# Values behind the feature sums, prologue copies on VectorE, and an earlier last gate root

## The edit

In the prologue, four copies that ScalarE made between the feature activations of sequence 0 go to VectorE, as does the copy of sequence 1's transposed rows; the values of sequence 1 go ahead of the queries of sequence 0, and the warm-up transposes are laid out anew. VectorE masks the sums of sequence 0 before its query features. In the loop, the values of the next sequence go behind the sums. GpSimd makes the last gate root two scatters sooner.

```diff
             scatter_y(1)
-            scatter_rows(48, 52)
+            scatter_rows(48, 50)
             root_norm(SEQS - 1)
+            scatter_rows(50, 52)
...
             transpose_x(0)
-            keep_warm(6, B[0])
+            keep_warm(4, B[0])
             key_rows(0)
             query_rows(0)
             values(0)
-            keep_warm(2, B[0])
             keys(0)
...
             nc.tensor.matmul(B[7][:, 0:E], wp_raw[:, :], simT[:, :], start=True, stop=True).then_inc(s_gfold, 1)
-            keep_warm(8, B[5])
+            keep_warm(6, B[5])
+            values(1)
+            keep_warm(6, B[5])
             queries(0)
-            values(1)
+            keep_warm(6, B[5])
             sums(0)
...
                     rank(q)
+                sums(s)
                 if s + 1 < SEQS:
                     values(s + 1)
-                sums(s)
...
             exps(0, 1)
-            act.wait_ge(s_cols_ps, 1)
-            nc.scalar.activation(simT[:, :], B[6][:, P:P + E], ACT.Copy).then_inc(s_cols, 1)
-            take_x(1)
             exps(0, 2)
-            nc.scalar.activation(w1_sb[:, :, F:CW], B[6][:, P + E:P + E + E * CH].rearrange("p (e c) -> p e c", e=E),
-                                 ACT.Copy).then_inc(s_b1_cols, 1)
-            nc.scalar.activation(gate_w[:, 0:D], B[6][:, 0:D], ACT.Copy).then_inc(s_gw, 1)
-            act.wait_ge(s_gfold, 1)
-            nc.scalar.activation(gate_w[:, D:GW], B[7][:, 0:E], ACT.Copy).then_inc(s_gw, 1)
             exps(0, 3)
...
             nc.vector.tensor_reduce(bo_mean[:, 0:1], bo[:, :], AX.X, ALU.add).then_inc(s_bo, 1)
+            dve.wait_ge(s_cols_ps, 1)
+            nc.vector.tensor_copy(simT[:, :], B[6][:, P:P + E]).then_inc(s_cols, 1)
+            nc.vector.tensor_copy(gate_w[:, 0:D], B[6][:, 0:D]).then_inc(s_gw, 1)
+            nc.vector.tensor_copy(w1_sb[:, :, F:CW], B[6][:, P + E:P + E + E * CH].rearrange("p (e c) -> p e c", e=E))\
+                .then_inc(s_b1_cols, 1)
+            dve.wait_ge(s_xT, 2)
+            nc.vector.tensor_copy(xT[:, 1, :], B[4]).then_inc(s_xT_sb, 1)
             features(0, 0)
...
             features(0, 1)
+            dve.wait_ge(s_gfold, 1)
+            nc.vector.tensor_copy(gate_w[:, D:GW], B[7][:, 0:E]).then_inc(s_gw, 1)
...
+            dve.wait_ge(s_mask4, 1)
+            mask_sums(0)
             features(0, 2)
+            features(0, 3)
             dve.wait_ge(s_bo, 9)
...
-            dve.wait_ge(s_mask4, 1)
-            mask_sums(0)
-            features(0, 3)
```

## The computation

```python
q, k, v = split(x @ w_qkv)                       # 16 heads of 8
q_proj = elu1(einsum('bhnd,hdf->bhnf', q, proj_matrix))
k_proj = elu1(einsum('bhnd,hdf->bhnf', k, proj_matrix))
kv = einsum('bhnf,bhnd->bhfd', k_proj, v)
attn = einsum('bhnf,bhfd->bhnd', q_proj, kv) / (q_proj . k_proj.sum(n) + 1e-8)
x = layernorm(x + attn @ w_out + b_out)
proj = x @ Wp.T
gate = l2norm(proj) @ l2norm(sim_matrix).T / temperature
comb = softmax over the two largest gates, scattered to 8 experts
x = layernorm(x + sum_e comb_e * (gelu(x @ W1_e + b1_e) @ W2_e + b2_e))
```

## Where the time went without the edit

| | |
|---|---|
| median of three | 300.09 us (300.0 to 301.72) |
| profiled execution, its time and span | 299.75 us, 298.0 us |
| TensorE (PE) busy | 273.0 us, 92% |
| VectorE (DVE) busy | 196.6 us, 66% |
| ScalarE (ACT) busy | 195.3 us, 66% |
| GpSimd (POOL) busy | 175.0 us, 59% |
| the chain that ended last, by engine | PE 79%, DVE 9%, issue 3% |

### One profiled run, no edit

One profiled execution on the slowest core, in us unless ns is written; L12 is line 12 of the kernel. 1 busy time (PEld: TensorE's weight loads), 2 busy tenths in 40 slices (PEclk: granted clock), 3 DMA queues, 4 the chain that ended last, 5 costly groups with the idle time before them and its releaser, 6 DMA issues.

```text
span 298.0 us, 9585 instructions
## 1 busy us (share of the span) xinstructions
PE 273.0 (92%) x2926; PEld 235.7 (79%) x2926; DVE 196.6 (66%) x760; ACT 195.3 (66%) x523; POOL 175.0 (59%) x204
## 2 busy tenths in 40 slices
PE   6698999999999989979998999999999999999950
PEld 5574758576776757659897999999999999999940
DVE  2444568686868897887646665555454788988641
ACT  2747787878787878764574556655555667778432
POOL 3400111758585865878677777777776556677720
PEclk9959999999999999999999999999999999999977
DMA  5991001121101010234311232444424544443241
GB/s 147 334 293 53 35 4 37 39 65 39 64 29 38 31 37 21 75 82 109 89 63 39 91 94 74 114 113 112 109 72 141 157 134 146 160 134 117 84 141 36
DMA packets 23559, 27.97 MB, mean 94 GB/s; under 512 B 4250, under 2 KB 16584, under 8 KB 23510
## 3 DMA queue, kind: packets, MB, share of 16 engines
q1 hardware_dynamic: 19190, 18.82, 22.3%
q0 software_dynamic: 4320, 8.53, 8.1%
HBM read 16.17 MB, written 11.62 MB: 93 GB/s over the span
## 4 chain that ended last, share of the span: by engine, by line
PE 79%; DVE 9%; issue 3%; DMA 2%; ACT 2%; POOL 2%; DVEq 1%; SPq 0%; ACTq 0%; POOLq 0%
PE pair L739 20%; PE pair L756 10%; PE bank L756 9%; PE bank L580 4%; PE pair L566 3%; PE bank L617 3%; PE bank L627 3%; PE bank L533 3%; PE bank L635 3%; PE pair L542 3%; PE pair L559 3%; PE bank L608 2%; PE bank L656 2%; DVE inv_den L976 2%; PE pair L729 2%
## 5 line engine op out<-in xcount | busy, mean ns | idle before, releaser
L910 ACT ACTIVATE h<-pair,w_t 128x128 f32<-128x128 f32 x284 | 81.0, 368 | 53.1 <-PE pair L739 50.6
L429 POOL DMA_INDIRECT expert_rows<-y_sb,xt x71 | 71.3, 1004 | 32.3 <-issue 16.8
L418 POOL DMA_INDIRECT routed_rows<-x,slot_of x64 | 70.3, 1098 | 23.3 <-issue 16.2
L739 PE MATMUL pair<-xtT,w_t 128*128 128x128 f32 x568 | 76.0, 277 | 0.9 <-DVE w_t L1243 0.8
L739 PEld LDWEIGHTS pair<-xtT,w_t 128*128 128x128 f32 x568 | 69.0, 192 | 2.6 <-DVE w_t L1243 2.2
L1243 DVE COPY w_t<-w_sb 128x516 f32 x71 | 32.6, 460 | 22.4 <-issue 21.5
L828 ACT ACTIVATE expo<-pair 128x1024 f32<-128x1024 f32 x32 | 32.8, 1026 | 12.3 <-PE pair L566 8.2
L756 PE MATMUL pair<-w_sb,h 128*128 x288 | 38.1, 275 | 0.4 <-ACT h L910 0.4
L756 PE MATMUL bank<-w_sb,h 128*128 x280 | 37.1, 275 | 0.0
L756 PEld LDWEIGHTS pair<-w_sb,h 128*128 128x128 f32 x288 | 35.0, 192 | 0.6 <-issue 0.6
L756 PEld LDWEIGHTS bank<-w_sb,h 128*128 128x128 f32 x280 | 34.1, 192 | 0.0
(11 more groups left out here) (204 smaller groups left out, 446.5 us busy)
## 6 DMA issues: line engine op xcount, KB each, us to landing
xt<-routed_rows SPq DMA_DIRECT2D x71, 66.0 KB, 1.9
yb<-expert_rows SPq DMA_DIRECT2D x7, 512.0 KB
x_tok<-in_L_attn_x_dram SPq DMA_DIRECT2D x8, 256.0 KB, 2.7
w_sb<-in_L_ffn_W_dram SPq DMA_DIRECT2D x1, 2048.0 KB, 9.4
out_dram<-z SPq DMA_DIRECT2D x7, 256.0 KB, 2.5
expert_rows<-y_sb,xt POOLq DMA_INDIRECT x71, 2.4
routed_rows<-x,slot_of POOLq DMA_INDIRECT x64
routed_rows<-pad_rows SPq DMA_DIRECT2D x8, 66.0 KB
```

The costliest lines, as they stand in the source:

```text
L418: pool.indirect_dma_start(out=xs_dram, out_offset=bass.IndirectOffsetOnAxis(ap=slot_of[:, s, t, k:k + 1], axis=0), in_=x2[:, s * T + t, :] ...
L429: pool.indirect_dma_start(out=y_dram, out_offset=bass.IndirectOffsetOnAxis(ap=xt_u[:, i % XR, D:D + 1], axis=0), in_=y_sb[:, i % YR, :], i ...
L739: mm = nc.tensor.matmul(B[i % 2][:, cols(c)], w1_t[:, i % WR, cols(c)], xtT[:, i % 2, :], start=True, stop=True)
L910: ins = nc.scalar.activation(h[:, i % 2, cols(c)], B[i % 2][:, cols(c)], ACT.Gelu, bias=w1_t[:, i % WR, F + c:F + c + 1])
```

## Forecast, written ahead of the run

The prediction took TensorE to bound the loop and nearly all the tail. Prologue 4.0, loop 0.3 and last gate root 1.0 us sum to 5.3 us, so 294.8 us, range 293.2 to 297.2.

## Timing with the edit

Run time went down by 1.4%.

The changed kernel takes 295.51 us, the median of six runs (295.19 to 297.32), beside 300.04 us for the kernel before (298.32 to 301.72): a ratio of 0.9863, with a 95% interval of 0.9822 to 0.9905. The profiled execution took 295.28 us, with a span of 293.5 us.

The account below looks back on a forecast made before the run.

Parts of the forecast that it names:

- the sum of 5.3 us: Whole kernel: 4.0 us from the prologue, 0.3 from the loop and 1.0 from the tail, giving 294.8 us.
- Prologue, forecast at 4.0 us sooner: Prologue: clock stays at its upper level, queries end 3.4 us sooner, ScalarE loses 0.6 us; first loop keys 4.0 sooner.
- Loop, forecast at 0.3 us from earlier masking: Loop: values behind the sums let masking start earlier, saving at most 0.1 us per sequence, 0.3 us in all.
- Last gate root, forecast at 1.0 us: Tail: VectorE waits 1.2 us for the last gate root; two scatters fewer ahead give back about 1.0 us.
- The step that failed: Loop to end: TensorE bounds the loop and nearly all the tail, so the prologue's 4.0 us should reach the end.
- a share in filling TensorE: Prologue: values and transposes fill TensorE while ScalarE works, with the clock expected at its upper level; no separate size.
- The feared way to a slower kernel: Prologue into first sequence: added VectorE waits keep the clock at 0.50 beyond the sums, about 303 us; chance of slower 0.03.

## Review

### Why the prediction was right, and which of its steps missed

The forecast was 294.8 us, in a range of 293.2 to 297.2, and faster by over 1% with a chance of 0.87. Measured were 295.51 us against 300.04, a ratio of 0.9863. That the sum of 5.3 us came so near the measured 4.5 is in part luck: in the first profile of the changed kernel a chance gain at the start and a loop term that was too small stand against losses in the tail that the forecast did not have.

**The main cause is TensorE's clock in the prologue.** In the kernel before, TensorE stood idle for 2.56 us, waiting for a small copy (`simT`) that ScalarE made behind its feature activations; in the 6.4 us after it the granted clock was 0.50, the 1.2 GHz level; in the changed kernel that stretch has 1.00. With that idle time filled by 24 warm-up transposes and nothing else changed, the clock stayed at 1.00, the 2.4 GHz level, and the kernel took 296.64 us beside 301.03, in a second set 296.30 beside 299.54 (ratio 0.9895, interval 0.9848 to 0.9942). The changed kernel took 295.70 us in that second set (0.9881, 0.9832 to 0.9929). So filling that idle time alone gives most of the measured gain, 3.2 of 3.8 us by these medians, and what the rest of the change adds is not beyond the intervals. The traces put the clock's part in the prologue lower, at 2.5 us; the kernel with the filled idle time owes a further 1.0 to 1.5 us to a shorter last stage (below).

**Prologue, forecast at 4.0 us sooner: right.** From the first feature activation to the first denominators (`den`, made once for each sequence) it took 17.33 us before and 13.16 after, 4.17 us less. Of this 2.47 us come with the clock alone; the other 1.7, by subtraction, with the copies moved off ScalarE and the new order, which were not tried apart. With fewer early warm-up transposes alone the activation came 0.29 us sooner in one profile. The whole profile of the changed kernel shows 5.37 us there; the remaining 0.9 is chance, as the two first key matmuls take 1.17 to 2.08 us from one execution to the next, even in kernels that are alike up to there. The chance is when the clock reaches its upper level: the trace's first record of the granted clock, at 1.00, begins at 5.31, 5.51, 6.73 and 7.41 us in four such kernels, where the two matmuls, begun at 5.2 us, took 1.17, 1.28, 1.89 and 2.07 us. The Trainium skill, "TensorE: Matmul & The Clock Gate", "The HAM clock gate", says that the array starts at its lower clock, that activity releases it, and that the number of slow matmuls at the start varies with the run. These records and durations agree with that; the rows of the profile read 1.00 from the start only because no clock is on record before.

**Loop, forecast at 0.3 us from earlier masking: mis-sized, and by a cause that was not named.** From the first to the seventh denominators the kernels with sums ahead of values take 91.56 or 91.57 us in four profiles, the kernel before, that with the prologue alone and that with fewer early warm-ups 92.36 to 92.38: 0.80 us. The two profiles with only the idle time filled, which have the old order too, lie between, at 92.05 and 92.04. Most of the difference falls in one iteration, which took 15.85 us before and 15.24 after. VectorE builds the first tile list there, between query features and denominators. Before, the list ended at 104.93 us, after TensorE had finished the denominators at 104.33. Timeline of VectorE in the kernel before:

```profile
98.61 0.42 DVE L967 TENSOR_TENSOR kv_m<-bank,mask 128x256 f32<-128x256 f32 x1 [0.62 <-PE bank L580]
...
102.56 0.45 DVE L1065 TENSOR_SCALAR full<-nf_a 128x8 f32<-128x8 f32 x1
...
104.78 0.15 DVE L1089 CAST tab<-part_f 128x1 int32<-128x1 f32 x1
...
104.91 0.28 DVE L974 TENSOR_SCALAR den<-bank 128x128 f32<-128x128 f32 x1
```

and in the changed kernel:

```profile
92.42 0.42 DVE L961 TENSOR_TENSOR kv_m<-bank,mask 128x256 f32<-128x256 f32 x1
...
96.42 0.17 DVE L1059 TENSOR_SCALAR full<-nf_a 128x8 f32<-128x8 f32 x1
...
98.32 0.15 DVE L1083 CAST tab<-part_f 128x1 int32<-128x1 f32 x1
...
98.83 0.29 DVE L968 TENSOR_SCALAR den<-bank 128x128 f32<-128x128 f32 x1 [0.28 <-PE bank L609]
```

The masking no longer waits 0.62 us, so the list is done in time and VectorE waits for TensorE again. About 0.3 of the 0.80 us belong not to the order but to one instruction of the list (`full`): it took 0.45 or 0.46 us in the three profiles at 92.4 us and 0.17 in the two at 92.0; why is open. Between the seventh denominators and tile 1 of the tail (a tile is 128 routed rows) 0.37 us are lost: GpSimd is still scattering when the norms are ready, its root starts at 114.76 us, and VectorE waits 0.49 us for it. Net 0.43 us.

**Last gate root, forecast at 1.0 us: right at its place, but not kept.** The wait of 1.2 us is gone, and the step from tile 11 to tile 12 falls from 3.41 to 2.09 us. With the root alone put back, that step is 3.41 us again, but the kernel takes 296.02 us, not to be told from 295.51. Over the next 16 tiles the kernel is slower by 0.5 to 0.7 us with the early root than with the late one (33.38 and 33.16 us against 32.66), and with the late one it is already slower by 0.71 than the kernel before (31.95). Why these tiles take longer was not isolated.

**The step that failed: that the lead should reach the end because TensorE bounds nearly all the tail.** The lead was 7.01 us at tile 12, 5.58 at tile 28, 5.30 at the last tile and 4.5 at the end. After the last tile TensorE bounds little: the last load waits until the last scattered rows have landed, 3.72 us in the changed kernel (3.45 in its second profile) and 3.00 before. In the kernel with only the idle time filled it was 2.32 and 2.17 us, and from the last tile to the end it took 23.24 and 22.81 us, against 24.27 before and 25.07 and 24.62 changed. Part of the 22.81 is the clock once more: it was still 1.00 when the last matmuls began, and they took 1.99 us instead of 2.9. So the kernel with the filled idle time ends, by the medians, within 0.6 us of one that was 1.7 us ahead of it in the prologue. The Trainium skill, "DMA: Bandwidth & Descriptors", "Anatomy of one DMA", says that a transfer's semaphore rises only when the last byte is confirmed in the target memory, which can take surprisingly long for HBM. The rows agree so far as the wait stands behind the last issue, with 2.17 to 3.92 us. It is 3.45 to 3.92 us in the four profiles with sums ahead of values and 2.17 to 3.37 in the five with the old order, that with the changed prologue alone among them (2.76); what makes it longer is open, and no run was made for it.

**The warm-up transposes, to which the forecast gave a share in filling TensorE: not needed.** Without the three new blocks the clock stays at 1.00 and the way from the first activation to the first denominators takes 12.87 us, against 13.12 with them; the kernel then took 296.53 us beside 295.70, with overlapping intervals.

The feared way to a slower kernel, a clock of 0.50 beyond the sums, was not seen in the prologue of any changed profile. It was seen elsewhere: at the loop's end, in the changed kernel's second profile (last section).

### What to carry to other kernels

Where the granted clock of a stretch is low, look at what TensorE waited for just before it: a copy of 0.2 us behind other work on a busy engine cost 2.5 us here, and both filling the wait and the change here, which moves the copy to a free engine, kept the clock up. Try the fill alone first, since it tells what the clock is worth before any order is changed. Follow a lead from stage to stage to the end, with two profiles at least: part of it can be chance at the start, and a drain of DMA can take it back behind the last tile.

### What was not expected of the hardware

- The clock can also fall behind shorter waits, in some executions of the same program; the waits behind the loop's end, 0.7 to 0.8 us each, stand in all nine profiles, and it fell there in two. In the second profile of the changed kernel it was 0.55 and 0.60 in two stretches behind the loop's end, where the first had 1.00, and the way from the seventh denominators to tile 1 took 15.81 us, against 14.21 in the first (from 114.65 to 130.46, and from 114.08 to 128.29). Busy time by stretch of that second profile:

```profile
126.00:128.00 2.00, 2.00 (x16) 1.73 (x20) 1.42 (x3) 0.21 (x2) 1.62 (x2) 0.55 0.37 94
128.00:130.00 2.00, 2.00 (x40) 1.43 (x32) 0.52 (x2) 1.98 (x9) 1.47 (x2) 0.60 0.34 97
```

- With the idle time filled and the root late, the second profile fell to 0.70 from 158 to 162 us, soon after TensorE had waited 0.84 us for what hangs on the last gate root, and lost 1.3 us between tiles 12 and 28 (33.24 us, against 31.95 before). The five other profiles with the late root have that wait too, and the clock did not fall there. So the price of such a wait varies from one execution to the next; that the waits bring the clock down was not tested here.
